# Cross-attention and routed low-rank FFN: another order of the first query pairs and of M, and a third slot for the queries' halves

### What does this kernel compute?

```
# x, ctx: (16, 256, 2048) float32; for each of the 16 batches
z  = layernorm(x)                                   # over 2048
q  = softmax(Wq z, over the 64 rows of a head) * 64**-0.5   # 8 heads
k  = softmax(Wk ctx, over the 2048 columns);  v = Wv ctx
context = k v^T per head;  out = Wo (context^T q) + bo
x2 = x + out / max(norm(out over 256 channels), 1e-12) * g * sqrt(256)
# feed-forward on layernorm(x2), rows of 2048, 8 experts of rank 64, top 2
y  = sum_e weight_e * (layernorm(x2) A_e^T) B_e^T
x3 = x2 + y
```

### What does the change do?

The context of block 2 goes ahead of the first query pair, and that of block 3 ahead of the second pair. `values`, `out_weights`, the rows of M and both of its halves stand one step earlier in the query stage, `q_total` of a pair stands before the subtraction of the next, and the copies of the context stand before later query work. The transposed queries' source `kx` has three slots instead of two; the third one is also the memory of the squares of x2, which had tiles of their own.

```diff
-Q_BANKS = [(0, 1), (0, 1), (0, 1), (2, 3), (0, 1), (2, 3), (0, 1), (2, 3)]
+Q_BANKS = [(0, 1), (0, 1), (2, 3), (0, 1), (2, 3), (0, 1), (2, 3), (0, 1)]
-        kx = sb("kx", [P, 2, N], F16)
+        kx = sb("kx", [P, 3, N], F16)
-        sqt = sb("sqt", [P, 512], F32)
-        sqa = sb("sqa", [P, 2, DIM], F32)
+        sqt = kx[:, 2, 0:1024].bitcast(F32)
+        sqa = kx[:, 2, 1024:2048].bitcast(F32).rearrange("p (k c) -> p k c", k=2)
...
+                    pool.wait_ge(q_in[2], f.at(32, 32))
...
-            def q_high(a, s):
+            def q_high(a, f, s):
                 act.wait_ge(q_nrm, a.at(8, s + 1))
-                if s >= 2:
-                    act.wait_ge(q_in[s % 2], a.at(64, 16 * (s // 2)))
+                if s >= 3:
+                    act.wait_ge(q_in[s % 3], a.at(32 if s % 3 == 2 else 48, 16 * (s // 3)))
+                elif s == 2:
+                    if f:
+                        act.wait_ge(ha_ready, f.at(1, 1))
...
# ScalarE
                     q_exponent(a, 0)
-                    q_exponent(a, 1)
-                    q_high(a, 0)
                     act.wait_ge(kc_ready, a.at(1, 1))
                     nc.scalar.activation(kc[:, HI, :, :], ps[:, KC_BANK:KC_BANK + 2, :], ACT.Copy,
                                          scale=1.0 / (S_K * S_C)).then_inc(kc_hi, 1)
+                    q_high(a, f, 0)
+                    q_exponent(a, 1)
...
-                    if s == 7:
+                    if s == 6:
                         act.wait_ge(m_read, a.at(4, 4))
                         nc.scalar.activation(mm[:, HI, :, :], mf, ACT.Copy).then_inc(m_hi, 1)
...
# VectorE
                     q_total(a, 0)
-                    q_subtract(a, 1)
                     dve.wait_ge(kc_hi, a.at(1, 1))
                     low(kc[:, LO, :, :], ps[:, KC_BANK:KC_BANK + 2, :], 1.0 / (S_K * S_C),
                         kc[:, HI, :, :]).then_inc(kc_split, 1)
+                    q_subtract(a, 1)
...
-                    if a and s == 4:
+                    if a and s in (4, 5):
+                        m_rows(a, s - 4)
+                    if a:
+                        q_total(a, s - 1)
+                    if a and s == 3:
                         dve.wait_ge(bd_hi, a.at(1, 1))
                         nc.vector.tensor_tensor(bd[:, LO, :], bdf, bd[:, HI, :], ALU.subtract).then_inc(bd_split, 1)
-                    if a and s in (5, 6):
-                        m_rows(a, s - 5)
-                    if a and s == 7:
+                    if a and s < PAIRS:
+                        q_subtract(a, s)
+                    if a and s == 6:
                         dve.wait_ge(m_hi, a.at(1, 1))
                         nc.vector.tensor_tensor(mm[:, LO, :, :], mf, mm[:, HI, :, :], ALU.subtract).then_inc(m_split, 1)
-                    if a and s < PAIRS:
-                        q_subtract(a, s)
-                    if a:
-                        q_total(a, s - 1)
...
# TensorE
-                elif s in (1, 2):
-                    pe.wait_ge(q_sub, a.at(8, s))
-                elif s == 3:
+                elif s == 1:
+                    pe.wait_ge(q_sub, a.at(8, 1))
+                elif s == 2:
                     pe.wait_ge(kc_split, a.at(1, 1))
...
                     context(a, 0, 2)
+                    context(a, 2, 3)
                     q_pair(a, f, 0)
-                    context(a, 2, 3)
+                    context(a, 3, 4)
                     q_pair(a, f, 1)
-                    context(a, 3, 4)
...
+                    if a and s == 2:
+                        values(a)
                     if f:
                         y_pair(f, s - 2)
-                    if a and s == 2:
-                        values(a)
-                    if a and s in (4, 5):
-                        out_weights(a, s - 4)
+                    if a and s in (3, 4):
+                        out_weights(a, s - 3)
```

More of the change, by code:

```diff
@@ L183, in build @@
         q_exp, q_sum, q_rcp, q_nrm = sem("q_exp"), sem("q_sum"), sem("q_rcp"), sem("q_nrm")
-        qs_hi, qs_lo, q_go, q_in = sem("qs_hi"), sem("qs_lo"), sem("q_go"), [sem("q_in0"), sem("q_in1")]
+        qs_hi, qs_lo, q_go, q_in = sem("qs_hi"), sem("qs_lo"), sem("q_go"), [sem(f"q_in{i}") for i in range(3)]
         o_ready, ss_done, ss_floor, r_ready = sem("o_ready"), sem("ss_done"), sem("ss_floor"), sem("r_ready")
@@ L266, in turn_q @@
                 sp.sem_inc(q_go, 1)
-                sp.dma_start_transpose(qn_blocks[:, 16 * s:16 * s + 16, :], kx[:, s % 2, :]).then_inc(q_in[s % 2], 16)
+                sp.dma_start_transpose(qn_blocks[:, 16 * s:16 * s + 16, :], kx[:, s % 3, :]).then_inc(q_in[s % 3], 16)
             def store(f, k):
@@ L344, in square @@
                         pool.wait_ge(sq_done, f.at(7, p - 1))
-                    nc.gpsimd.tensor_tensor(sqt[:, :].rearrange("p (t c) -> p t c", t=2), two, two,
+                    nc.gpsimd.tensor_tensor(sqt.rearrange("p (t c) -> p t c", t=2), two, two,
                                             ALU.mult).then_inc(sq_made, 1)
                     pool.wait_ge(sq_made, f.at(8, p + 1))
-                    nc.gpsimd.tensor_tensor(sqa[:, :, :], sqa[:, :, :], sqt[:, :].rearrange("p (t c) -> p t c", t=2),
+                    nc.gpsimd.tensor_tensor(sqa[:, :, :], sqa[:, :, :], sqt.rearrange("p (t c) -> p t c", t=2),
                                             ALU.add).then_inc(sq_done, 1)
@@ L359, in q_low @@
                 pool.wait_ge(qs_hi, a.at(8, s + 1))
-                nc.gpsimd.tensor_tensor(qs[:, s % 2, :, LO, :], ke[:, (s % 4) * 2:(s % 4) * 2 + 2, :],
-                                        qs[:, s % 2, :, HI, :], ALU.subtract).then_inc(qs_lo, 1)
+                nc.gpsimd.tensor_tensor(qs[:, s % 3, :, LO, :], ke[:, (s % 4) * 2:(s % 4) * 2 + 2, :],
+                                        qs[:, s % 3, :, HI, :], ALU.subtract).then_inc(qs_lo, 1)
             def inverse_norm(a, p):
@@ L453, in k_high @@
                 elif f:
-                    act.wait_ge(q_in[0], f.at(64, 64))
-                    act.wait_ge(q_in[1], f.at(64, 64))
+                    act.wait_ge(q_in[0], f.at(48, 48))
+                    act.wait_ge(q_in[1], f.at(48, 48))
                 nc.scalar.activation(kx[:, HI, :], kraw[:, j % 2, :], ACT.Copy, scale=S_K).then_inc(kx_hi, 1)
@@ L473, in q_high @@
                     act.wait_ge(kt_in[LO], a.at(64, 64))
-                nc.scalar.activation(qs[:, s % 2, :, HI, :], ke[:, (s % 4) * 2:(s % 4) * 2 + 2, :],
+                nc.scalar.activation(qs[:, s % 3, :, HI, :], ke[:, (s % 4) * 2:(s % 4) * 2 + 2, :],
                                      ACT.Copy).then_inc(qs_hi, 1)
@@ L565, in body @@
                     q_exponent(a, s)
-                    q_high(a, s - 1)
+                    q_high(a, f, s - 1)
                 for p in range(PAIRS + 2 if a else 0):
@@ L570, in body @@
                     if p == 0:
-                        q_high(a, PAIRS - 1)
+                        q_high(a, f, PAIRS - 1)
                     if p >= 2:
@@ L998, in o_pair @@
             def o_pair(a, p):
-                pe.wait_ge(q_in[p % 2], a.at(64, 16 * (p // 2) + 16))
+                pe.wait_ge(q_in[p % 3], a.at(32 if p % 3 == 2 else 48, 16 * (p // 3) + 16))
                 if p == 0:
@@ L1002, in o_pair @@
                 elif p == 1:
-                    pe.wait_ge(q_sub, a.at(8, 7))
+                    pe.wait_ge(q_sub, a.at(8, 8))
                 elif p >= 3:
```

### What does the profiler show before the change?

The page is one execution under the profiler, slowest core; times in us unless marked ns, Lnnn a source line. Parts: engine busy times, 40 slices in busy tenths (PEclk is TensorE's granted clock), DMA queues, the critical chain, the costliest instruction groups (busy, mean ns, idle before and its releaser), DMA issues.

```text
span 2400.5 us, 41412 instructions
## 1 busy us (share of the span) xinstructions
PE 2194.6 (91%) x17264; PEld 1489.0 (62%) x17264; DVE 1690.3 (70%) x2728; ACT 1013.0 (42%) x1393; POOL 1134.8 (47%) x802
## 2 busy tenths in 40 slices
PE   4679999999999999999999989999999999999996
PEld 1455766657566665756666566675756666566664
DVE  5667767677686777768677776777668677776762
ACT  5345353443534444353453524435353443524430
POOL 0074472635537164462626437164562626437163
PEclk8799999999999999999999999999999999999997
DMA  9357374674747467283755738467384755737350
GB/s 290 101 106 167 71 175 95 168 135 106 158 97 176 97 144 172 65 182 89 176 123 117 157 92 180 96 151 158 74 175 92 182 112 132 147 98 169 62 132 36
DMA packets 695691, 315.50 MB, mean 131 GB/s; under 512 B 668880, under 2 KB 669264, under 8 KB 687184
## 3 DMA queue, kind: packets, MB, share of 16 engines
q1 hardware_dynamic: 695504, 312.86, 57.5%
HBM read 111.48 MB, written 33.55 MB: 60 GB/s over the span
## 4 chain that ended last, share of the span: by engine, by line
PE 49%; DVE 26%; DMA 7%; ACT 6%; POOL 6%; issue 4%; SPq 2%; POOLq 0%; DVEq 0%; ACTq 0%
PE ps L867 13%; PE ps L869 13%; PE ps L868 13%; DMA kq<-kx 7%; DVE kx L585 4%; PE ps L915 3%; PE ps L911 3%; DVE ke L724 3%; DVE qmx L720 3%; PE ps L912 3%; DVE opnd L585 3%; DVE qsum L730 3%; POOL kx L360 2%; POOL ke L355 2%; DVE stage L652 1%
## 5 line engine op out<-in xcount | busy, mean ns | idle before, releaser
L355 POOL TENSOR_TENSOR ke<-ke,qrcp 128x1024 f32<-128x1024 f32 x128 | 243.9, 1905 | 604.1 <-DVE qrcp L736 604.1
L867 PE MATMUL ps<-ct_m,kq 128*128 128x256 f16 x1024 | 289.4, 283 | 52.8 <-DVE ct_m L833 44.5
L867 PE MATMUL ps<-kq,ct_m 128*128 128x128 f16 (+1 forms) x1536 | 315.8, 239 | 15.2 <-ACT ke L440 15.2
L868 PE MATMUL ps<-kq,ct_m 128*128 128x128 f16 (+1 forms) x1536 | 315.4, 238 | 0.0
L869 PE MATMUL ps<-kq,ct_m 128*128 128x128 f16 (+1 forms) x1536 | 315.1, 238 | 0.0
L867 PE MATMUL ps<-xh,wb 128*128 128x256 f16 x1024 | 280.9, 274 | 12.4 <-DVE x2t L741 9.4
L461 ACT ACTIVATE ke<-ke 128x1024 f32<-128x1024 f32 x128 | 135.1, 1056 | 372.2 <-DVE ke L724 372.2
L868 PE MATMUL ps<-ct_m,kq 128*128 128x256 f16 x1024 | 289.3, 283 | 0.0
L869 PE MATMUL ps<-ct_m,kq 128*128 128x256 f16 x1024 | 288.7, 282 | 0.0
L360 POOL TENSOR_TENSOR kx<-ke,kx 128x1024 f16<-128x1024 f32 x128 | 279.4, 2183 | 19.5 <-ACT kx L474 19.4
L474 ACT ACTIVATE kx<-ke 128x1024 f16<-128x1024 f32 x128 | 135.2, 1056 | 361.5 <-DMA kq<-kx 244.4
(11 more groups left out here) (153 smaller groups left out, 5361.5 us busy)
## 6 DMA issues: line engine op xcount, KB each, us to landing
stage<-in_x SPq DMA_DIRECT2D x32, 1024.0 KB, 5.9
x2t<-in_xt SPq DMA_DIRECT2D x64, 512.0 KB, 4.7
out<-x2t SPq DMA_DIRECT2D x64, 512.0 KB, 5.2
stage<-in_ctx SPq DMA_DIRECT2D x30, 1024.0 KB, 6.6
wb<-in_aT SPq DMA_DIRECT2D x1, 4096.0 KB, 17.6
x2t<-in_bT SPq DMA_DIRECT2D x2, 2048.0 KB, 15.1
kq<-kx SPq DMA_TRANSPOSE x256, 4.4
stage<-in_ctx SPq DMA_DIRECT2D x3, 512.0 KB, 6.4
```

The lines of the kernel that those rows point to most:

```text
L355: nc.gpsimd.tensor_tensor(e, e, r, ALU.mult).then_inc(q_nrm, 1)
L867: nc.tensor.matmul(acc, l_hi, r_hi, start=first, stop=False)
L868: nc.tensor.matmul(acc, l_hi, r_lo, start=False, stop=False)
```

### How fast was the old version?

| what | value |
|---|---|
| median of 3 runs | 2398.89 us (2397.79 to 2400.26) |
| the profiled execution | 2402.34 us, span 2400.5 us |
| granted TensorE clock, mean of the span | 0.958 |
| PE busy | 2194.6 us (91%) |
| DVE busy | 1690.3 us (70%) |
| POOL busy | 1134.8 us (47%) |
| ACT busy | 1013.0 us (42%) |
| chain that ended last | PE 49%; DVE 26%; DMA 7%; ACT 6%; POOL 6%; issue 4%; SPq 2% |

### What was predicted before the run?

TensorE, busy 91% of the span, was taken to set the pace. About 4 us at the start plus 2.8 and 1.4 us for M, together about 8 us in 14 to 15 turns, less 10 us, gave 2292 us, range 2262 to 2335.

### What happened to the run time?

Faster: a run takes 5.4% less time than it did.

The changed kernel takes 2268.33 us (2267.46 to 2269.32, 4 runs) against 2398.94 us before (2397.79 to 2400.26, 4 runs): 130.6 us less, ratio 0.9456 with a 95% interval of 0.9439 to 0.9472.

A forecast was written before the change was run, and what follows sets the result against it.

The forecast's parts named there:

- The start: First query pair: context block 2 covers the wait for normalised x, removing 7 us a turn; about 4 us stay.
- the 12 us at stake: TensorE's waits ahead of the first query and first output pairs, plus slow matmuls behind them: some 12 us a turn.
- M's low half: 4.2 us a turn: First output pair: M ready earlier removes 2.8 us of waiting and 1.4 us of slow clock a turn.
- M in time because it is a round (one query pair) earlier: Ahead of the first output pair: M becomes ready a round of roughly 5 us earlier.
- M in time because the query half no longer waits for the transpose of a slot used two pairs before: ScalarE's copy of M no longer sits behind a query half waiting for a 4.25 us transpose.
- The size: Whole kernel: about 8 us in 14 to 15 turns, 110 to 120 us, less 10 us for small waits.
- The rival: Query rounds: VectorE's chain sets the pace, gains return as waits with slow clock, time 2410 us; slower had chance 0.03.

The follow-up runs named there:

- the later orders alone: Kernel before with values, out_weights, M's rows and halves one step earlier and sums ahead of the next subtraction; start and two slots unchanged: 2320.88 us, ratio 0.9671.
- The start alone: Kernel before with only context block 2 ahead of the first query pair, block 3 ahead of the second, banks and copies to match: 2360.62 us, ratio 0.984.

### Why was the prediction right?

The forecast was 2292 us, range 2262 to 2335 us, faster with 0.94. The measured 2268.33 us is 130.6 us less where about 107 were forecast. The main cause is that TensorE no longer stands still at two places of a turn, nor runs at half clock behind the stop. It waited 44.5 us in all for M's low half and 71.4 us for the normalised x ahead of the first query pair. The first wait is gone and the second is left in the first turn alone (7.8 us), TensorE's mean granted clock rose from 0.958 to 0.985, and a turn in the middle of the execution fell from 143.35 to 135.38 us.

- **The start: 7 us a turn at stake, 4 expected to stay.** Right, with the context matmuls in front of the first query pair. In that turn the wait of 3.97 us and the half clock behind it (5.03 against 2.59 us for the twelve matmuls) make 6.4 us. Of these 0.42 us come back ahead of the second query pair, 0.28 us for the split context and 1.18 us for the transposed h, so 4.5 us stay. The "5.1 us a turn" for this wait was a misreading that went into the 12 us at stake and not into the forecast: the 82.4 us hold two waits of 11 and 12 us outside the repeating turns, and in these the wait was 4.0 us on average.
- **M's low half: 4.2 us a turn, 2.8 of stop and 1.4 of slow clock.** The stop was right, the reason for the 1.4 us was not. The stop of 2.76 us went, and the feed-forward output behind the first output pair now starts 2.62 us after the first matmul of that pair instead of 4.48: 4.6 us with the stop. But the slow clock did not set these 4.48 us. In two of the 15 repeating turns of the kernel before, the clock stayed up behind the stop, and the feed-forward output still started 4.47 us after it, behind a wait of 1.69 us for VectorE's finished output. So VectorE set that time. With the later orders alone the feed-forward output waits there no more, so it is the new order that moved it. A wait of 1.48 us for a finished output is new, ahead of the last feed-forward output of the query stage. From the first feed-forward output on, 3.5 us are won.
- **M in time because it is a round (one query pair) earlier.** Shown. With only the part from `values` (the product of context and Wv) to M moved earlier, and the sums ahead of the subtractions, the kernel took 2320.88 us, 79.4 us less, and the wait for M's low half was gone.
- **M in time because the query half no longer waits for the transpose of a slot used two pairs before.** This step failed. The changed kernel with two slots took 2269.38 us, the same as with three. The third slot alone, in the old order, took 2378.53 us, 21.7 us less, and left 26.9 of the 44.5 us. It is a second way to shorten the same wait, and it adds nothing that can be measured.
- **The size: "about 8 us in 14 to 15 turns", less 10 us for small waits.** 8.0 us is what the turn in the middle won, and two terms were mis-sized. The gain is in all 16 turns (130.6 us over 16 is 8.2 us), and the 10 us of small waits did not come on top of those already taken off inside the 4 us of the start. With 8 us for one and a half more turns these make 22 of the 24 us by which the forecast was too slow. That the two halves come out as a sum of 8 us holds some luck: the start won 4.5 us for 4 and the rest 3.5 us for 4.2, and without `values` moved it would have been less, as the next point shows.
- **The rival: VectorE's chain paces the rounds and gives everything back.** It holds in part for the start by itself. The start alone took 2360.62 us, 39.6 us less instead of about 64. TensorE waited 39.2 us for the transposed h, where the kernel before had 1.4 us. The prediction treated the two halves as a plain sum and did not see what `values` does there: its 1.3 us of matmuls, moved ahead of the first feed-forward output, fill half of that wait. With `values` alone put back the kernel took 2293.09 us and the wait was 39.2 instead of 19.1 us. These 25 us are more than the 11.9 us by which the two orders together beat the sum of each alone; what takes the rest no run separates.
- **The sums ahead of the subtractions** were not priced. With them alone put back the kernel took 2289.48 us, 21 us more, 1.3 us a turn: VectorE stands 3.08 us ahead of the low half of the block-diagonal context (the context with everything outside each head's own block set to zero), because that chain runs over the sum, GpSimd's division and ScalarE's query half.

For the half clock, the Trainium skill's page "TensorE: Matmul & The Clock Gate", section "Part 1: The HAM clock gate", gives the array two clocks, 1.2 GHz after idling and 2.4 GHz when busy. The trace agrees: matmuls of 512 columns start every 0.43 us or every 0.21 us, at a granted clock of 0.51 or 1.00.

### What carries over to other kernels?

Where the busiest engine waits once a turn for another, look for work in its own later order whose operands have landed. Here 5 us of context matmuls covered a 4 us wait, and 1.3 us of `values` covered half of the next one. Look at what stands behind a wait too: for the first query pair, 3.97 us of waiting were followed by 2.44 us of slow clock. But count that in full only if nothing else would have stopped TensorE right behind it; in the one turn that shows it, 1.0 of the 2.44 us was the net price, and behind the stop for M none of it. Before adding a buffer for a wait, try the earlier place in the order. Both shortened the same chain here, and with the order changed the buffer was worth nothing.

### What was not expected of the hardware?

**VectorE's low half of M takes 2.90 us after and 1.23 us before, for the same operation.** The instruction over all turns, before and after (duration min/median/max in ns):

```profile
L833 DVE TENSOR_TENSOR ct_m<-ct_m x16: 1224/1226/1226, 146.0 to 2298.8; 128x1024 f16<-128x1024 f32 x16
```

```profile
L843 DVE TENSOR_TENSOR ct_m<-ct_m x16: 2896/2898/2904, 139.9 to 2162.3; 128x1024 f16<-128x1024 f32 x16
```

VectorE and GpSimd after, in a turn in the middle of the execution:

```profile
1083.05 2.90 DVE L843 TENSOR_TENSOR ct_m<-ct_m 128x1024 f16<-128x1024 f32 x1
...
1082.73 2.13 POOL L362 TENSOR_TENSOR kx<-ke,kx 128x1024 f16<-128x1024 f32 x1
```

and GpSimd in the changed kernel with the sums put back behind the subtractions, where VectorE's instruction (1.16 us) began at 1096.01, ahead of GpSimd's:

```profile
1096.17 2.75 POOL L357 TENSOR_TENSOR ke<-ke,qrcp 128x1024 f32<-128x1024 f32 x1 [1.22 <-DVE qrcp L742]
...
1101.85 1.90 POOL L357 TENSOR_TENSOR ke<-ke,qrcp 128x1024 f32<-128x1024 f32 x1 [0.83 <-DVE qrcp L742]
```

GpSimd's instruction began at 1082.73 and ended at 1084.86, and VectorE's ended 1.09 us later, about its length alone. So the one that begins second waits for the other: VectorE loses 1.7 us, or GpSimd 0.85 us (2.75 against 1.90). The Trainium skill's page "SBUF — State Buffer", section "SBUF: two separate sides", says that a VectorE instruction with two SBUF inputs and a GpSimd instruction that reads SBUF lock each other out for their whole length. The rows agree, both ways round. The 1.48 us wait that is new in the changed kernel stands directly behind this instruction, since the finished output comes after it on VectorE (`x2t`). That the collision causes it is read from the rows; no run took the collision away by itself.

The collision was there before the change too, at the low half of the block-diagonal context, which is half as large:

```profile
L828 DVE TENSOR_TENSOR ct_m<-ct_m x16: 629/2068/2069, 126.0 to 2276.8; 128x512 f16<-128x512 f32 x16
```

```profile
1129.94 1.90 POOL L355 TENSOR_TENSOR ke<-ke,qrcp 128x1024 f32<-128x1024 f32 x1 [2.83 <-DVE qrcp L736]
1130.32 2.07 DVE L828 TENSOR_TENSOR ct_m<-ct_m 128x512 f16<-128x512 f32 x1
```

After the change it takes 0.63 us, as GpSimd now begins second (in the middle turn at 1064.42 us, VectorE at 1064.25):

```profile
L838 DVE TENSOR_TENSOR ct_m<-ct_m x16: 627/628/629, 120.7 to 2143.5; 128x512 f16<-128x512 f32 x16
```

So the new order freed one subtraction of VectorE (1.4 us) and blocked another (1.7 us).

**The same wait does not always cost the clock.** With `values` put back behind the first feed-forward output, TensorE stood 2.52 us in each of the 15 repeating turns, ahead of the same matmuls. In 8 of 15 turns they ran on at a granted clock of 1.00, in 7 the clock fell, which cost 1.5 to 1.7 us. Filling 1.3 us of the wait, as the changed kernel does, left no slow turn among the 15.

**A slow clock does not always cost its time.** In the kernel before, the clock stayed up in one of the 15 turns behind the wait for the normalised x, and in two behind the stop for M. TensorE in such turns:

```profile
666.93 0.39 PE L867 MATMUL ps<-wq,opnd 128*128 128x512 f16 x1 [3.83 <-DVE opnd L585]
676.33 0.39 PE L867 MATMUL ps<-wq,opnd 128*128 128x512 f16 x1 [1.28 <-DVE ke L724]
...
1870.82 0.27 PE L867 MATMUL ps<-ct_m,kq 128*128 128x256 f16 x1 [2.79 <-DVE ct_m L833]
1875.29 0.28 PE L867 MATMUL ps<-xh,wb 128*128 128x256 f16 x1 [1.69 <-DVE x2t L741]
```

From the first query pair to the second (first two lines) it took 9.40 us instead of 10.39 in the turn with the slow clock: 1.0 us of the 2.44 us was won, as TensorE then waited 1.28 us for VectorE's subtraction. Behind the stop for M (last two lines) it took 4.47 instead of 4.48 us: nothing was won.
